# Another order for the turns of an attention stage: hT and gT of the next chunk behind the second rows, scores in two halves, tanh a turn later

## The diff under test

No operation is added or taken out; the order within the turns of the attention stage changes on four engines. PE takes first rows and key side of chunk i+1 in turn i, behind attention out of chunk i-1 and the first half of the scores of chunk i; the second half of the scores ends the turn. Router, tanh and comb rows move to the next turn on PE and ACT. DVE begins its turn with the residual and takes the maxima of chunk i where it took those of i-1; its first rows run a chunk further ahead. On POOL split rows lead the turn and combine ends it, behind both `deviation` calls. The probabilities wait for `rsum_done` in place of `x2_done`.

```diff
--- before.py
+++ after.py
@@ -458,17 +458,19 @@
                                         ALU.mult).then_inc(comb_done, 1)
 
             deviation(0, 0)
+            deviation(0, 1)
+            gate_values(0)
             for i in range(NC_ + 2):
+                if i >= 2:
+                    split_rows(i - 2)
                 if i + 1 < NC_:
-                    deviation(0, i + 1)
+                    gate_values(i + 1)
+                if 1 <= i <= NC_:
+                    deviation(1, i - 1)
+                if i + 2 < NC_:
+                    deviation(0, i + 2)
                 if i >= 4:
                     combine(i - 4)
-                if 1 <= i <= NC_:
-                    deviation(1, i - 1)
-                if i < NC_:
-                    gate_values(i)
-                if i >= 2:
-                    split_rows(i - 2)
             combine(NC_ - 2)
             for c in range(NC_):
                 shared_hidden(c)
@@ -543,7 +545,7 @@
                 for q in range(BPC):
                     act_e.wait_ge(max_done, BPC * c + q + 1)
                     wait(act_e, pT_mm, BPC * (c - 1) + q + 1)
-                    wait(act_e, x2_done, c)
+                    wait(act_e, rsum_done, c)
                     for r, w in enumerate((slice(0, P), slice(P, SW))):
                         ins = nc.scalar.activation(probs[:, q, w], attn_ps[q][:, w], ACT.Exp,
                                                    bias=neg_max[:, 2 * q + r:2 * q + r + 1],
@@ -623,23 +625,26 @@
 
             act_e.wait_ge(qk_mm, 1)
             nc.scalar.activation(wqk[:], bank[3][:, 0:D], ACT.Copy, scale=float(D) ** -0.5).then_inc(wqk_ready, 1)
-            for i in range(NC_ + 2):
-                if i < NC_:
-                    modulated_rows(i)
+            modulated_rows(0)
+            key_side(0)
+            for i in range(NC_ + 3):
                 if 1 <= i <= NC_:
                     probabilities(i - 1)
+                if i >= 3:
+                    router_tanh(i - 3)
+                if 1 <= i <= NC_:
                     values(i - 1)
                     transposed_probabilities(i - 1)
-                if i < NC_:
-                    key_side(i)
-                if i >= 2:
+                if 2 <= i < NC_ + 2:
                     normalised(i - 2)
-                if i >= 2:
+                if i >= 5:
+                    comb_rows(i - 5)
+                if i + 1 < NC_:
+                    modulated_rows(i + 1)
+                if 2 <= i < NC_ + 2:
                     expert_rows(i - 2)
-                if i >= 2:
-                    router_tanh(i - 2)
-                if i >= 4:
-                    comb_rows(i - 4)
+                if i + 1 < NC_:
+                    key_side(i + 1)
             for c in range(NC_):
                 if c in COMB_BEFORE:
                     comb_rows(COMB_BEFORE[c])
@@ -710,22 +715,21 @@
                                            wv_g[c % 2][:, t // 2, :], start=True, stop=True)
                 ins.then_inc(v_mm, 1)
 
-            def scores(c):
-                if c == 0:
+            def scores(c, q):
+                if c == 0 and q == 0:
                     keep_warm(WARM_GAP)
                 pe.wait_ge(gT_done, c + 1)
                 g, h = gT[c % 2], hT[c % 2]
-                for q in range(BPC):
-                    wait(pe, pT_done, BPC * (c - 1) + q + 1)
-                    r0 = slice(SEQ * q, SEQ * q + P)
-                    r1 = slice(SEQ * q + P, SEQ * (q + 1))
-                    s = attn_ps[q]
-                    nc.tensor.matmul(s[:, 0:P], g[:, r0], h[:, r0], start=True, stop=False)
-                    nc.tensor.matmul(s[:, 0:P], ident[:], causal[:], start=False, stop=True)
-                    nc.tensor.matmul(s[:, P:2 * P], g[:, r1], h[:, r0], start=True, stop=True)
-                    nc.tensor.matmul(s[:, 2 * P:SW], g[:, r1], h[:, r1], start=True, stop=False)
-                    nc.tensor.matmul(s[:, 2 * P:SW], ident[:], causal[:], start=False,
-                                     stop=True).then_inc(s_mm, 1)
+                wait(pe, pT_done, BPC * (c - 1) + q + 1)
+                r0 = slice(SEQ * q, SEQ * q + P)
+                r1 = slice(SEQ * q + P, SEQ * (q + 1))
+                s = attn_ps[q]
+                nc.tensor.matmul(s[:, 0:P], g[:, r0], h[:, r0], start=True, stop=False)
+                nc.tensor.matmul(s[:, 0:P], ident[:], causal[:], start=False, stop=True)
+                nc.tensor.matmul(s[:, P:2 * P], g[:, r1], h[:, r0], start=True, stop=True)
+                nc.tensor.matmul(s[:, 2 * P:SW], g[:, r1], h[:, r1], start=True, stop=False)
+                nc.tensor.matmul(s[:, 2 * P:SW], ident[:], causal[:], start=False,
+                                 stop=True).then_inc(s_mm, 1)
 
             def transposed_probabilities(c):
                 for q in range(BPC):
@@ -820,24 +824,28 @@
                                               ident[:])
                 ins.then_inc(yT_mm, 1)
 
-            for i in range(NC_ + 2):
-                if i < NC_:
-                    first_rows(i)
+            first_rows(0)
+            key_side(0)
+            for i in range(NC_ + 3):
+                if i >= 3:
+                    router(i - 3)
                 if 1 <= i <= NC_:
                     values(i - 1)
+                    transposed_probabilities(i - 1)
+                if i >= 5:
+                    comb_rows(i - 5)
+                if 1 <= i <= NC_:
+                    attention_out(i - 1)
                 if i < NC_:
-                    key_side(i)
-                if 1 <= i <= NC_:
-                    transposed_probabilities(i - 1)
-                    attention_out(i - 1)
-                if i >= 2:
+                    scores(i, 0)
+                if i + 1 < NC_:
+                    first_rows(i + 1)
+                if 2 <= i < NC_ + 2:
                     second_rows(i - 2)
+                if i + 1 < NC_:
+                    key_side(i + 1)
                 if i < NC_:
-                    scores(i)
-                if i >= 2:
-                    router(i - 2)
-                if i >= 4:
-                    comb_rows(i - 4)
+                    scores(i, 1)
 
 
 
@@ -1037,6 +1045,10 @@
             link(clamp(ga_row[:], D))
             dve.sem_inc(ga_row_done, 1)
             link(clamp(modT[:, GB, :], BATCH))
+            sum_stats(0, 1)
+            mean_variance(0, 1)
+            variance_eps(0, 1)
+            normalised_rows(1)
 
             def split_pair(wd, u, n):
 
@@ -1081,30 +1093,30 @@
             for i in range(NC_ + 3):
 
 
-                a, b, r, d = i + 1, i - 1, i - 3, i - 4
-                has_a, has_b, has_r, has_d = (0 <= k < NC_ for k in (a, b, r, d))
+                a, b, r, d = i + 2, i - 1, i - 3, i - 4
+                has_i, has_a, has_b, has_r, has_d = (0 <= k < NC_ for k in (i, a, b, r, d))
                 if has_b:
-                    maxima(b, 0)
+                    residual(b)
                 if has_d:
                     route(d, 5)
-                if has_b:
-                    maxima(b, 1)
+                if has_i:
+                    maxima(i, 0)
                 if has_d:
                     route(d, 6)
-                if has_a:
-                    sum_stats(0, a)
+                if has_b:
+                    sum_stats(1, b)
                 if has_d:
                     route(d, 7)
-                if has_a:
-                    mean_variance(0, a)
+                if has_i:
+                    maxima(i, 1)
                 if has_d:
                     route(d, 8)
-                if has_a:
-                    variance_eps(0, a)
+                if has_b:
+                    mean_variance(1, b)
                 if has_d:
                     route(d, 9)
                 if has_b:
-                    sum_inverses(b)
+                    variance_eps(1, b)
                 if has_d:
                     route(d, 10)
                 if i == 0:
@@ -1115,23 +1127,24 @@
                     v.memset(acc[:, FP32_STEPS * CT:], 0.0)
                     dve.wait_ge(shared_in, 16 * 4)
                     split_pair(wd_shared, 0, 0)
+                if has_a:
+                    sum_stats(0, a)
                 if has_r:
                     route(r, 0)
                 if has_a:
-                    normalised_rows(a)
+                    mean_variance(0, a)
                 if has_r:
                     route(r, 1)
-                if has_b:
-                    residual(b)
+                if has_a:
+                    variance_eps(0, a)
                 if has_r:
                     route(r, 2)
-                if has_b:
-                    sum_stats(1, b)
+                if has_i:
+                    sum_inverses(i)
                 if has_r:
                     route(r, 3)
-                if has_b:
-                    mean_variance(1, b)
-                    variance_eps(1, b)
+                if has_a:
```

(1 more changed line is left out.)

## The program it belongs to

```python
mod = (silu(c) @ wmod).reshape(16, 6, 1, 128)
sa, ca, ga, sb, cb, gb = (mod[:, k] for k in range(6))
ga, gb = (sign(g) * maximum(abs(g), 0.25) for g in (ga, gb))
h = layernorm(x) * (1 + ca) + sa
K, Q, V = h @ Wk, h @ Wq, h @ Wv
x = x + ga * (softmax(causal(Q @ K.T / sqrt(128))) @ V)
h = layernorm(x) * (1 + cb) + sb
scores = sigmoid(h @ gate_w.T) + gate_bias
# best 4 of 8 groups of experts (by the group's maximum), then best 6 experts, normalised -> comb
routed = sum over experts e of comb[:, e] * ((silu(h @ eg[e].T) * (h @ eu[e].T)) @ ed[e].T)
x = x + gb * (shared(h) + routed)
```

## Baseline

| | |
|---|---|
| time, median of 3 runs | 368.44 us (365.36 to 370.01) |
| profiled execution, its own time | 366.13 us |
| its span | 364.3 us |
| granted TensorE clock, mean | 0.986 |
| PE busy | 330.8 us (91%) |
| DVE busy | 311.0 us (85%) |
| ScalarE (ACT) busy | 214.9 us (59%) |
| POOL busy | 222.1 us (61%) |

### Profiler output for the unedited kernel

One profiled execution on the slowest core, in us unless ns is written; L12 is line 12 of the kernel. 1 busy time (PEld: TensorE's weight loads), 2 busy tenths in 40 slices (PEclk: granted clock), 3 DMA queues, 4 the chain that ended last, 5 costly groups with the idle time before them and its releaser, 6 DMA issues.

```text
span 364.3 us, 6276 instructions
## 1 busy us (share of the span) xinstructions
PE 330.8 (91%) x1623; PEld 251.5 (69%) x1623; DVE 311.0 (85%) x872; ACT 214.9 (59%) x452; POOL 222.1 (61%) x226
## 2 busy tenths in 40 slices
PE   8778868888668999999999999999999999999993
PEld 4567657776555667777777777777777777777661
DVE  3776799997796579999999999999999999999564
ACT  1355877666757756565665656565656656565441
POOL 3122366554474568685868777686858687877440
PEclk9999999999969999999999999999999999999998
DMA  4470000000001689192939476674939393855034
GB/s 130 129 186 0 3 1 14 17 1 18 14 16 30 149 162 211 34 216 57 213 76 184 102 150 136 116 169 83 196 56 226 80 198 77 175 113 117 0 104 130
DMA packets 24598, 37.26 MB, mean 102 GB/s; under 512 B 9968, under 2 KB 20352, under 8 KB 21248
## 3 DMA queue, kind: packets, MB, share of 16 engines
q1 hardware_dynamic: 24576, 37.00, 46.4%
HBM read 33.82 MB, written 3.17 MB: 102 GB/s over the span
## 4 chain that ended last, share of the span: by engine, by line
POOL 37%; issue 24%; PE 14%; ACT 11%; DVE 8%; DMA 3%; POOLq 1%; SPq 0%; ACTq 0%; DVEq 0%
POOL weighted L483 29%; ACT xn L521 3%; POOL wd_lo L493 2%; POOL gu_lo L491 2%; DVE hidden L1054 2%; ACT hid_hi L599 2%; ACT probs L548 2%; PE bank L805 2%; PE bank L763 2%; POOL gu_lo L489 2%; PE bank L689 1%; DMA ga_all<-ga_dram 1%; POOL rstd L420 1%; DMA x_all<-x 1%; PE bank L709 1%
## 5 line engine op out<-in xcount | busy, mean ns | idle before, releaser
L483 POOL TENSOR_TENSOR weighted<-silu,comb_b 128x512 f32<-128x512 f32 x104 | 135.4, 1302 | 58.9 <-ACT silu L584 58.7
L584 ACT ACTIVATE silu<-bank 128x512 f32<-128x512 f32 x112 | 67.0, 598 | 46.3 <-PE bank L787 45.9
L785 PE MATMUL bank<-h_hi,gu_lo 128*128 128x512 f32 x224 | 93.4, 417 | 0.3 <-issue 0.2
L1059 DVE TENSOR_TENSOR hid_lo<-hidden,hid_hi 128x512 fp32r<-128x512 f32 x98 | 81.6, 833 | 11.0 <-ACT hid_hi L599 3.2
L786 PE MATMUL bank<-h_lo,gu_hi 128*128 128x512 f32 x224 | 88.7, 396 | 0.0
L787 PE MATMUL bank<-h_hi,gu_hi 128*128 128x512 f32 x224 | 88.6, 395 | 0.0
L599 ACT CAST hid_hi<-hidden 128x512 fp32r<-128x512 f32 x98 | 61.0, 622 | 46.1 <-DVE hidden L1054 45.7
L1054 DVE TENSOR_TENSOR hidden<-bank,weighted 128x512 f32<-128x512 f32 x104 | 70.6, 679 | 6.9 <-POOL weighted L483 6.7
L1066 DVE TENSOR_TENSOR acc<-bank,acc 128x512 f32<-128x512 f32 x106 | 71.5, 675 | 0.1
L785 PEld LDWEIGHTS bank<-h_hi,gu_lo 128*128 128x128 f32 x224 | 42.2, 188 | 24.5 <-DVE hidden L1054 12.9
L787 PEld LDWEIGHTS bank<-h_hi,gu_hi 128*128 128x128 f32 x224 | 42.2, 188 | 10.2
(11 more groups left out here) (168 smaller groups left out, 484.4 us busy)
## 6 DMA issues: line engine op xcount, KB each, us to landing
comb_b<-comb_dram SPq DMA_DIRECT2D x52, 512.0 KB, 6.9
x_all<-x SPq DMA_DIRECT2D x8, 256.0 KB, 6.7
out<-y SPq DMA_DIRECT2D x8, 256.0 KB, 2.3
gu_raw<-w_gu SPq DMA_DIRECT2D x28, 64.0 KB, 4.0
comb_dram<-combT SPq DMA_DIRECT2D x8, 128.0 KB, 2.3
wd_raw<-w_down SPq DMA_DIRECT2D x26, 32.0 KB, 3.2
ga_all<-ga_dram SPq DMA_DIRECT2D x1, 768.0 KB, 6.3
wmod_sb<-wmod SPq DMA_DIRECT2D x1, 384.0 KB, 3.4
```

The source lines that it names most:

```text
L483: nc.gpsimd.tensor_tensor(weighted[c % 2][:], silu[c % 2][:], comb_b[u][:, chunk_cols(c)], ALU.mult).then_inc(weighted_done, 1)
L584: nc.scalar.activation(silu[c % 2][:], gate_ps[c % 2][:], ACT.Silu).then_inc(silu_done, 1)
L785: nc.tensor.matmul(dst[:], gu_lo[u][:, half, :], hi, start=True, stop=False)
L1059: v.tensor_tensor(hid_lo[c % 2][:], hidden[c % 2][:], hid_hi[c % 2][:], ALU.subtract).then_inc(low_done, 1)
```

## Expected

The prediction took a loop between ScalarE and TensorE (10.8 us a turn) as the bound, VectorE close behind at 10.27. From 368.4 us, about 3 us gain over seven turns and about 1 us either way gave 364.8 us, range 360.0 to 370.0.

## On the chip

The edit cost 5.0% of the run time.

The changed kernel took 386.84 us (median of 4 runs, 382.51 to 387.70) against 367.66 us for the kernel before (4 runs, 365.36 to 370.01): a ratio of 1.0497, 95% interval 1.0445 to 1.0549. The profiled execution took 387.70 us, its span is 385.9 us, and TensorE's mean granted clock 0.943 (before: 0.986). Slower by 5%, where a change within 2% was forecast.

The account below looks back on a forecast made before the run.

Parts of the forecast that it names:

- a change within 2%: Whole kernel: chance 0.75 of a time within 2%, against 0.17 faster and 0.08 slower by over 2%.
- The new loop of ScalarE and TensorE at about 9.8 us: Attention stage: with router and comb rows out from between scores and first rows, the loop takes about 9.8 us.
- the forecast 3 us: Attention stage: gain of about 3 us over seven turns, with the late combine counted against it.
- Full turns meet VectorE's 10.27 us: Full attention turns: VectorE's unchanged 10.27 us becomes the limit; about 0.5 us won in each, about 1 us in others.
- I estimate 11.2 us for the two turns that have both: Turns with combine behind the first rows' deviation on GpSimd: TensorE's comb rows, ahead of attention out, wait; 11.2 us.
- the deviation for the first rows ahead of combine (1.01 us): GpSimd's turn: combine now stands behind this 1.01 us deviation and takes 0.82 us for its first half alone.
- Head and tail "about 1 us in all either way": Attention stage's ends: head still waits for gates, last rows slightly later in VectorE's order; about 1 us either way.
- The expert passes do not change: Expert passes, over two thirds of the time: no change.
- The strongest way to the other side: Attention stage: second maximum waits for last scores; with late combine every turn grows to about 12 us, giving 377 us.
- The sum: Whole kernel: from 368.4 us, with about 3 us gain and about 1 us either way, to 364.8 us.

## Afterwards

### Why the prediction was wrong

The main cause: TensorE takes its queue in order, and the change put comb rows ahead of attention out and of all that follows it in the turn, while on GpSimd it put combine, which comb rows need, at the turn's end, behind split rows, gate values and both deviations. TensorE waited 17.7 us for combine (10.7 of them ahead of the last residual), and full turns grew from 10.65 us to 14.5 and 15.0. With a second buffer for comb and comb rows one turn later, the rest of the order left as changed, the kernel took 371.6 us in place of 386.8 (before in those runs: 367.9). With combine moved ahead of the deviations on GpSimd alone it took 377.3 us, and full turns took 10.6.

Point by point:

- **The new loop of ScalarE and TensorE at about 9.8 us: right in direction, even a little long.** Turns ahead of any routing took 9.1 and 9.3 us from residual to residual (before: 9.6 and 11.3). With the wait for combine gone, late turns took 8.9 and 8.5 us (before: 10.45 and 9.85), and all seven 68.7 us where they had taken 73.1. That gain of 4.4 us is not the forecast 3 us come true: the 3 us were net of a late combine, and the 4.4 us came only once combine was no longer waited for.
- **Full turns meet VectorE's 10.27 us: right only where the wait is gone.** There they took 10.5 us, with VectorE busy for 10.3; in the kernel as changed another loop set them.
- **"I estimate 11.2 us for the two turns that have both" (combine and the deviation for the first rows): this step failed.** It saw that combine comes later and that comb rows wait for it ahead of attention out, and mis-sized the loop. Measured were 14.5 and 15.0 us, and 12.3 and 11.9 in two more turns that have only one deviation. The cost it named, the deviation for the first rows ahead of combine (1.01 us), was not new. In the kernel before, combine came straight behind that deviation as well (start us, duration us):

```profile
51.10 1.01 POOL L420 TENSOR_TENSOR rstd<-var_eps,half_neg 128x4 f32<-128x4 f32 x1 [0.15 <-DVE var_eps L927]
52.07 0.73 POOL L454 TENSOR_TENSOR comb<-masked,rest 128x256 f32<-128x256 f32 x1
```

  The 1.01 us that it quotes are those of the deviation for the second rows, which the operation on shift behind it shows; both take the same time. New ahead of combine are split rows, gate values and the deviation for the second rows, and these wait for work of the same turn on the other engines. What the sum left out is therefore the rest of the loop: comb rows hold back attention out, behind it come scores, first rows, second rows and key side, and behind these, by two branches, what GpSimd needs ahead of combine: the second maximum with VectorE's small steps behind it, and h2T for split rows. From key side to key side one round of the loop took 14.4 us in the trace.
- **It also left out the clock.** TensorE's mean granted clock was 0.80 to 0.91 in those turns (1.00 before). In the second of the two full turns the fall followed the wait: TensorE worked 0.6 of 4.0 us in front of comb rows, and in the 3.7 us behind the mean granted clock was 0.54. A pair of matmuls of attention out took 0.43 us then and 0.22 otherwise, so six of them cost 1.3 us more (6 x 0.21). The Trainium skill, "TensorE: Matmul & The Clock Gate", Part 1, has the array's clock at either 1.2 or 2.4 GHz by how busy the engine has lately been; the factor of two between those pairs agrees. In the first full turn it fell ahead of any wait for combine, behind a pause of 2.0 us for VectorE's first rows, and about 1.7 us of that turn's 14.5 went there; behind the same pause, with two buffers for comb, it stayed at 1.00. So the clock made the turns longer, and in the first one it was not the wait for combine that began its fall. With the scores in one piece the clock stayed at 1.00 in that place, and the first full turn still took 13.7 us.
- **Head and tail "about 1 us in all either way": wrong.** The first residual came 3.6 us later in the profile, and 2.0 to 3.7 us later in the five profiles whose head is ordered so. From the last residual to the first matmul that needs the comb rows of chunks 0 to 6 it took 22.7 us in place of 16.4, with a mean granted clock on TensorE of 0.56 (before: 0.79). Why is not settled. Combine stands behind more of GpSimd's work there, but that alone does not explain it: with combine ahead of the deviations in every turn the stretch still took 24.1 us, and with comb in two buffers and combine ahead in the last two turns 21.7, where two buffers alone had 20.9. Putting the scores of chunk 0 back in one piece moved the time by less than the runs scatter (371.2 us). With two buffers for comb about 4 us of the loss thus remain, and their cause is open; one more set of comb rows that this experiment leaves for the end has a part in them that was not measured.
- **The expert passes do not change: right.** From that matmul to the end it was 252.0 us before and 252.7 after.
- **The strongest way to the other side, second maximum and late combine together, 377 us: the right neighbourhood with too small a price.** Both stand on the loop, but the second maximum alone was not the cause. With the scores in one piece its wait fell from 15.3 to 0.3 us, and the kernel still took 386.6 us, as the loop then closed over h2T and split rows instead.
- **The sum.** 368.4 less a gain of about 3 is 365.4, not the 364.8 us that was forecast; for the other 0.6 there is only the term of about 1 us "either way", which has no sign. Beside a miss of some 20 us this is nothing.

### What to carry to other kernels

In a software pipeline with in-order queues, price a new order by its closed loops, not by what each engine saves: take every wait that moved ahead of a step that all later steps need, follow it back through each engine's queue, including what merely stands in front there, until it meets itself one turn later; the sum around is the least length of the turn. Follow every branch, as a second one may be nearly as long. A step that is off the path (here the comb rows, needed by none of the next steps) belongs behind those that are on it, or needs a buffer more and a turn more of distance. A long wait, even one on the chain that ended last, need not be worth its length: of 15.3 us and 17.7 us of waits here, taking away the first changed nothing, and taking away the second gave back 15 us.

### What the hardware showed

The four first-row operations on VectorE (L942) took 1.95 us where GpSimd's combine ran beside them, and 1.12 us where GpSimd was idle. From the timeline and the chain of the changed kernel (start us, duration us, engine):

```profile
81.02 0.73 POOL L454 TENSOR_TENSOR comb<-masked,rest 128x256 f32<-128x256 f32 x1
81.09 1.95 DVE L942 TENSOR_SCALAR xn<-x_all,mean_var,rstd 128x128 f32<-128x128 f32 x4
81.83 0.61 POOL L457 TENSOR_TENSOR comb<-comb,wsum 128x256 f32<-128x256 f32 x1
```

```profile
14.85 1.12 DVE xn L942 x4
```

The Trainium skill, "SBUF — State Buffer", section "Who interferes with whom", says that VectorE and GpSimd share a pair of ports, that a `tensor_scalar` can need it under certain conditions on its operands, and that then whichever engine issues first makes the other wait; the 0.83 us more on VectorE, which started behind GpSimd, agree. They stood side by side in the order before as well (1.95 us there too), so this is part of the 10.3 us of a full turn on either side of the change.
